# A two-layer decoder on one core: the first layer's expert rows fetched by gathers in token order instead of scattered in slot order

**Profile.** The page is one execution under the profiler, slowest core; times in us unless marked ns, Lnnn a source line. Parts: engine busy times, 40 slices in busy tenths (PEclk is TensorE's granted clock), DMA queues, the critical chain, the costliest instruction groups (busy, mean ns, idle before and its releaser), DMA issues.

```text
span 921.5 us, 21617 instructions
## 1 busy us (share of the span) xinstructions
PE 765.6 (83%) x7545; PEld 490.7 (53%) x7545; DVE 587.2 (64%) x1812; ACT 374.8 (41%) x991; POOL 391.7 (43%) x540
## 2 busy tenths in 40 slices
PE   1899999867999999988839938877799999789990
PEld 0566666655555555545526526554345555457870
DVE  5878888745455677666617657886545575565554
ACT  1344444411455555630004323333477777204440
POOL 4100001104344556887634454553334465643550
PEclk9999999965799999999969967898599999899995
DMA  4990000012662111500019957320101111124437
GB/s 157 424 403 13 2 2 2 2 39 81 204 237 84 24 27 34 174 10 6 3 31 255 279 174 232 91 64 1 35 25 36 37 59 42 58 81 130 153 114 273
DMA packets 71497, 94.47 MB, mean 103 GB/s; under 512 B 12183, under 2 KB 62513, under 8 KB 70240
## 3 DMA queue, kind: packets, MB, share of 16 engines
q1 hardware_dynamic: 63376, 82.10, 27.4%
q0 software_dynamic: 8016, 11.00, 3.6%
HBM read 50.03 MB, written 52.77 MB: 112 GB/s over the span
## 4 chain that ended last, share of the span: by engine, by line
PE 51%; DVE 19%; issue 11%; POOL 8%; DMA 5%; ACT 3%; SPq 2%; POOLq 0%; DVEq 0%; ACTq 0%
PE bank L777 11%; PE bank L824 5%; PE bank L801 4%; PE bank L2099 4%; PE bank L1118 3%; PE bank L1537 3%; POOL xp_dram L1517 2%; DVE c_max L950 2%; DVE a_top L660 2%; PE bank L2112 2%; POOL rstd L448 2%; PE bank L470 2%; PE bank L1142 1%; DVE a_k L683 1%; PE bank L1346 1%
## 5 line engine op out<-in xcount | busy, mean ns | idle before, releaser
L889 ACT ACTIVATE c_e<-bank 128x512 f32<-128x512 f32 x256 | 132.0, 603 | 85.3 <-PE bank L824 57.6
L448 POOL TENSOR_TENSOR rstd<-moments,minus_half 128x1 f32<-128x1 f32 x80 | 47.6, 595 | 189.1 <-DVE moments L442 188.8
L950 DVE TENSOR_REDUCE c_max<-bank 128x2 f32<-128x512 f32 x128 | 83.0, 681 | 66.0 <-PE bank L801 65.9
L777 PE MATMUL bank<-c_e,c_vT 128*32 128x256 f32 x1024 | 70.3, 393 | 4.3 <-DVE c_att L938 4.2
L1517 POOL DMA_INDIRECT xp_dram<-both,m_slot x64 | 63.3, 989 | 22.9 <-issue 18.5
L777 PE MATMUL bank<-c_e,const 128*32 128x256 f32 x1024 | 68.3, 385 | 0.0
L824 PE MATMUL bank<-c_q,c_k 32*128 32x256 f32 x512 | 62.1, 430 | 4.5 <-DVE c_max L950 4.4
L2189 POOL DMA_INDIRECT back_dram<-c_e,t_to x39 | 37.9, 972 | 40.3 <-DVE t_to L2143 28.5
L590 ACT ACTIVATE a_pT<-bank 76x512 f32<-76x512 f32 x64 | 32.7, 590 | 50.6 <-PE bank L520 50.6
L1029 POOL TENSOR_TENSOR c_q<-c_qm,c_mx 128x512 f32<-128x512 f32 x16 | 20.2, 1265 | 75.8 <-ACT c_mx L911 75.8
L777 PEld LDWEIGHTS bank<-c_e,c_vT 128*32 128x32 f32 x1024 | 27.5, 110 | 42.3 <-issue 31.1
(11 more groups left out here) (293 smaller groups left out, 1807.7 us busy)
## 6 DMA issues: line engine op xcount, KB each, us to landing
xp_dram<-c_e SPq DMA_DIRECT2D x8, 2048.0 KB, 23.0
both<-back_dram SPq DMA_DIRECT2D x24, 512.0 KB, 4.2
back_dram<-both SPq DMA_DIRECT2D x16, 512.0 KB, 4.6
wgu<-in_W_gu SPq DMA_DIRECT2D x32, 256.0 KB, 4.0
d_x<-xp_dram SPq DMA_DIRECT2D x39, 128.5 KB
c_vT_in<-in_contextT SPq DMA_DIRECT2D x32, 128.0 KB, 2.2
wdn<-in_W_down SPq DMA_DIRECT2D x32, 128.0 KB, 5.0
xp_dram<-both SPq DMA_DIRECT2D x5, 536.0 KB, 4.7
```

The source lines that it names most:

```text
L448: nc.gpsimd.tensor_tensor(rstd[:, bass.ds(b, 1)], moments[:, b, 1:2], minus_half[:, 0:1], ALU.pow).then_inc(ready or rstd_ready, 1)
L777: mm = nc.tensor.matmul(bank[32 * j:32 * j + 32, pv, den * D:den * D + D], w, c_e[:, b % 2, par, j, half * D:half * D + D], start=(par == ...
L889: nc.scalar.activation(c_e[:, b % 2, par, j, :], bank[:, banks[j], :], ACT.Exp, scale=scale).then_inc(cross["e_ready"], 1)
L950: nc.vector.tensor_reduce(c_max[:, t % 2, 0, :, at:at + 1], bank[:, ring0(t, 8 * par + j), :].rearrange("p (a m) -> p a m", a=2), AX.X, AL ...
```

**Old kernel.**

| | before |
|---|---|
| median of 3 runs | 925.93 us |
| profiled execution, its time | 923.31 us |
| its span | 921.5 us |
| PE busy | 765.6 us (83%) |
| DVE busy | 587.2 us (64%) |
| ACT busy | 374.8 us (41%) |
| POOL busy | 391.7 us (43%) |
| PE idle between the last product of the shared expert and the first turn of an expert's rows | 15.55 us |

**Task.**

```python
def _L0_ffn(hidden_states, router_w, e_bias, W_gate, W_up, W_down, shared_gate, shared_up, shared_down):
    # T = 2048 tokens of D = 256, E = 32 experts, K = 4, C = 80 slots for each expert
    x = hidden_states.reshape(T, d)
    topk_idx, topk_w = _router(x, router_w, e_bias)
    expert_flat = topk_idx.reshape(-1)
    w_flat = topk_w.reshape(-1)
    tok_flat = jnp.repeat(jnp.arange(T, dtype=jnp.int32), K)
    sort_ix = jnp.argsort(expert_flat)
    e_sorted, tok_s, w_s = expert_flat[sort_ix], tok_flat[sort_ix], w_flat[sort_ix]
    counts = jnp.zeros(E, jnp.int32).at[e_sorted].add(1)
    group_start = jnp.concatenate([jnp.zeros(1, jnp.int32), jnp.cumsum(counts)[:-1]])
    pos = jnp.arange(T * K, dtype=jnp.int32) - group_start[e_sorted]
    valid = pos < C
    dest = e_sorted * C + jnp.where(valid, pos, 0)
    slots_token = jnp.zeros(EC, jnp.int32).at[dest].add(jnp.where(valid, tok_s, 0))
    slots_w = jnp.zeros(EC, w_s.dtype).at[dest].add(jnp.where(valid, w_s, 0.0))
    Xp = x[slots_token].reshape(E, C, d)
    G = jnp.einsum('ecd,edi->eci', Xp, W_gate)
    U = jnp.einsum('ecd,edi->eci', Xp, W_up)
    Y = jnp.einsum('eci,eid->ecd', jax.nn.silu(G) * U, W_down)
    Yf = Y.reshape(EC, d) * slots_w[:, None]
    out = jnp.zeros((T, d), x.dtype).at[slots_token].add(Yf)
    shared = jax.nn.silu(x @ shared_gate.T) * (x @ shared_up.T) @ shared_down.T
    return (out + shared).reshape(b, s, d)

def reference(x, ctx, ...):                      # x, ctx: (16, 128, 256) float32
    x = x + _L0_attn(_layernorm(x), ...)
    x = x + _L0_xattn(_layernorm(x), ctx, ctx)
    x = x + _L0_ffn(_layernorm(x), ...)
    x = x + _L1_attn(_layernorm(x), ...)
    x = x + _L1_xattn(_layernorm(x), ctx, ctx)
    x = x + _L1_ffn(_layernorm(x), ...)
    return x
```

**Modification.** The normalised rows are stored to DRAM in token order, one store for each batch. Each rank is split into its low four bits and the rest: DVE makes a one-hot row of 16 for the low part (`low_rows`) and one of 5 for the high part, GpSimd multiplies the latter by the token's number and by its weight (`mark_rows`), and TensorE adds the products of both over all tokens (`place_rows0`). The result holds, for each slot of each expert, its token and its weight. From it DVE takes the indices of 20 gathers (`index_rows`) and, after five more products (`slot_table0`), the weights and the destinations (`slot_rows`). A gather brings 128 rows, 16 slots of each of eight experts, and one turn puts them into place for these eight experts. The steps after the last batch of the cross-attention are written out in a new order. The array in slot order, its zeroing and its loads are gone.

```diff
+        low_ones = [[x[:, :, :].rearrange("p a b -> p (a b)").rearrange("p (e l) -> p e l", l=LO) for x in (m_sig, m_hid)]
+                    + [m_hT[:, :, :, :].rearrange("p a t c -> p (a t c)").rearrange("p (e l) -> p e l", l=LO),
+                       wgu[:, EX1].rearrange("p t i -> p (t i)").rearrange("p (e l) -> p e l", l=LO)],
+                    [back_in[:, b * 512:b * 512 + 512].rearrange("p (e l) -> p e l", l=LO) for b in range(RG)]]
+        marks = [[x.rearrange("p (g q e h) -> p g q e h", g=EX0 // EXG, q=2, h=HI) for x in y] for y in (
+            [flat[:, 320 * b:320 * b + 320] for b in range(3)]
+            + [m_hc[:, :, :].rearrange("p a b -> p (a b)")[:, 0:320]],
+            [back_in[:, 2048 + 320 * b:2368 + 320 * b] for b in range(RG)])]
+        high_ones = back_in[:, 3328:3968].rearrange("p (b e h) -> p b e h", b=RG, h=HI)
+        r_dest, r_wt = (m_hidT[:, t, :].rearrange("p (b e) -> p b e", b=RG) for t in range(KT))
+        r_low, r_high = (wdn[:, EX1, 128 * i:128 * i + 128].rearrange("p (b e) -> p b e", b=RG) for i in range(2))
...
+        r_masked = flat[:, 0:320].rearrange("p (a e h) -> p a e h", e=EXG, h=HI)
+        r_token = flat[:, 320:320 + GATHERS].rearrange("p (g h) -> p g h", h=HI)
+        r_none = flat[0:CAP, 352:384].rearrange("p (g e) -> p g e", e=EXG)
+        r_index = sb("r_index", [128, GATHERS], U32)
+        m_placed_at = bank[:, 0, 0:320].rearrange("p (a e h) -> p a e h", e=EXG, h=HI)
+        m_table = bank[0:CAP, 3, 0:64].rearrange("p (g q e) -> p g q e", q=2, e=EXG)
...
             elif part == 5:
                 dve.wait_ge(m_hot_ready, g + 1)
-                seq(tt(r_t[:, :, :, :], r_hot[:, :, :, :],
-                       r_own[:, :, :].unsqueeze(2).to_broadcast([128, RG, TOP0, EX0]), ALU.mult))
-                seq(nc.vector.tensor_reduce(r_w[:, :, :], r_t[:, :, :, :], AX.X, ALU.add))
-                seq(nc.vector.tensor_reduce(r_sum[:, :], r_w[:, :, :], AX.X, ALU.add))
+                await_count(dve, m_mark_ready, 2 * RG * g)
+                count.did(tt(folded[2], r_hot[:, :, 2, :], r_hot[:, :, 3, :], ALU.add))
+                seq(tt(r_wt, r_chosen[:, :, :], r_own[:, :, :], ALU.mult))
+                count.did(nc.vector.scalar_tensor_tensor(folded[3], folded[2], 2.0, folded[1], ALU.mult, ALU.add))
+                seq(nc.vector.tensor_reduce(r_sum[:, :], r_wt, AX.X, ALU.add))
+                count.did(nc.vector.scalar_tensor_tensor(
+                    r_dest, folded[3], float(NB * T),
+                    table("token")[:, RG * g:RG * g + RG].unsqueeze(2).to_broadcast([128, RG, EX0]), ALU.mult, ALU.add))
                 seq(ts(r_sum[:, :], r_sum[:, :], 1e-20, None, ALU.add))
                 seq(nc.vector.reciprocal(r_sum[:, :], r_sum[:, :]))
                 seq(ts(r_sum[:, :], r_sum[:, :], 2.5, None, ALU.mult))
-                count.did(tt(rows[:, at, D:D + TOP0], r_w[:, :, :],
-                             r_sum[:, :].unsqueeze(2).to_broadcast([128, RG, TOP0]), ALU.mult))
+                count.did(tt(r_wt, r_wt, r_sum[:, :].unsqueeze(2).to_broadcast([128, RG, EX0]), ALU.mult))
+                seq(ts(folded[0], r_chosen[:, :, :], -float(NB * T), float(NB * T), ALU.mult, ALU.add))
             elif part == 6:
                 dve.wait_ge(m_rank_in_psum, g + 1)
-                tt(r_t[:, :, :, :], r_hot[:, :, :, :], m_ranks.unsqueeze(2).to_broadcast([128, RG, TOP0, EX0]),
-                   ALU.mult).then_inc(r_taken, 1)
+                seq(tt(r_pos[:, :, :], folded[0], m_ranks, ALU.add))
+                seq(ts(r_part[:, :, :], r_pos[:, :, :], LO - 1, None, ALU.bitwise_and))
+                nc.vector.tensor_copy(r_low, r_part[:, :, :]).then_inc(r_taken, 1)
                 seq(nc.vector.tensor_reduce(r_all[:, :], r_chosen[:, :, :].rearrange("p b e -> p e b"), AX.X, ALU.add))
                 seq(tt(r_seen[:, :], r_seen[:, :], r_all[:, :], ALU.add))
             else:
                 dve.wait_ge(r_taken, g + 1)
-                seq(nc.vector.tensor_reduce(rank, r_t[:, :, :, :], AX.X, ALU.add))
-                count.did(ts(over, rank, float(CAP), DROPPED, ALU.is_ge, ALU.mult))
-                seq(nc.vector.scalar_tensor_tensor(slot.rearrange("p b k -> p (b k)"),
-                                                   r_pick[:, :, :].rearrange("p b k -> p (b k)"), float(CAP),
-                                                   rank.rearrange("p b k -> p (b k)"), ALU.mult, ALU.add))
-                seq(tt(slot, slot, over, ALU.add))
-                seq(ts(rows[:, at, D + 2 * TOP0:ROW], slot, 1.0, None, ALU.add))
-                ts(m_slot[:, at, :], slot, float(SLOTS), None, ALU.min).then_inc(m_slot_ready, 1)
+                if g == 0:
+                    dve.wait_ge(back_zero, 16 * NB)
+                await_count(dve, m_mark_ready, 2 * RG * g)
+                seq(ts(r_pos[:, :, :], r_pos[:, :, :], 4, None, ALU.logical_shift_right))
+                seq(nc.vector.tensor_copy(r_high, r_pos[:, :, :]))
+                tt(high_ones, r_high.unsqueeze(3).to_broadcast([128, RG, EX0, HI]),
+                   table("iota32")[:, 0:HI].unsqueeze(1).unsqueeze(2).to_broadcast([128, RG, EX0, HI]), ALU.is_equal
+                   ).then_inc(m_high_ready, 1)
+        def index_rows(dve):
+            count = dve_chain
+            dve.wait_ge(m_placed, NB // RG)
+            nc.vector.tensor_tensor(r_masked, m_placed_at,
+                                    table("lane").unsqueeze(1).unsqueeze(3).to_broadcast([128, 8, EXG, HI]),
+                                    ALU.mult).then_inc(m_slots_ready, 1)
+            dve.wait_ge(m_slots_ready, 1)
+            count.did(nc.vector.tensor_reduce(
+                r_token, r_masked.rearrange("p (g q) e h -> p g q h e", q=2)[:, :, 0], AX.X, ALU.add))
+            count.sync(dve)
+            count.did(nc.vector.tensor_scalar(r_index[:, :], r_token.rearrange("p g h -> p (g h)"), float(NB * T - 1), None,
+                                              ALU.add))
+            count.sync(dve)
+            nc.vector.tensor_scalar(r_index[:, :], r_index[:, :], NB * T - 1, None,
+                                    ALU.bitwise_and).then_inc(m_slots_ready, 1)
...
+        def slot_rows(dve):
+            count = dve_chain
+            dve.wait_ge(m_placed, NB // RG + 1)
+            count.did(nc.vector.tensor_copy(d_w[:, :].rearrange("p (g e) -> p g e", e=EXG), m_table[:, :, 1, :]))
+            count.did(nc.vector.tensor_scalar(r_none, m_table[:, :, 0, :], 0.0, float(NOWHERE), ALU.is_equal, ALU.mult))
+            count.sync(dve)
+            nc.vector.scalar_tensor_tensor(d_to[:, :].rearrange("p (g e) -> p g e", e=EXG), m_table[:, :, 0, :], -1.0, r_none,
+                                           ALU.add, ALU.add).then_inc(d_to_ready, EX0 // 2)
...
-        def send_slots(pool, b):
-
-            if b == 0:
-                pool.wait_ge(slots_zero, 16 * 14)
-                pool.wait_ge(back_to_ready, 1)
-            pool.wait_ge(m_slot_ready, b // RG + 1)
-            pool.wait_ge(m_h_ready, b + 1)
-            for k in range(TOP0):
-                pool.indirect_dma_start(
-                    out=xp_dram, out_offset=bass.IndirectOffsetOnAxis(ap=m_slot[:, b, k:k + 1], axis=0),
-                    in_=rows[:, b, :], in_offset=None, bounds_check=SLOTS - 1,
-                    oob_is_err=False).then_inc(rows_sent, 16)
+        def turned_at(n):
+            g, h = (n + EXG - 2) // EXG, (n - 2) % EXG
+            return HI * g + h if n >= 2 and h < HI and 1 <= g < EX0 // EXG else None
+        def turn_gathered(pe, k):
+            pe.wait_ge(e_in[k % 3], 16 * (k // 3 + 1))
+            await_count(pe, d_xT_ready, k - 1)
+            if k == 0:
+                pe.wait_ge(m_slots_ready, 1)
+            if k == 1:
+                pe.wait_ge(d_to_ready, EX0 // 2)
+            for t in range(KT):
+                mm = nc.tensor.transpose(bank[:, TURNED[k % 2], t * 128:(t + 1) * 128],
+                                         e_x[:, k // HI % 3, k % HI, t * 128:(t + 1) * 128], ident)
+            mm.then_inc(d_xT_in_psum, 1)
+        def keep_gathered(act, k):
+            act.wait_ge(d_xT_in_psum, k + 1)
+            await_count(act, d_gu_in_psum, EXG * (k // HI - 1))
+            at = LO * (k % HI)
+            nc.scalar.copy(e_xT[:, k // HI % 2, :, :, at:at + LO],
+                           bank[:, TURNED[k % 2], 0:D].rearrange("p (t e l) -> p t e l", t=KT, l=LO)
+                           ).then_inc(d_xT_ready, 1)
 
         def expert_tensor(pe):
             def step(n, u, uses):
-                if live(n, 0, EX0):
-                    pe.wait_ge(d_x_in[n // 2 % XBUF], 16 * (n // 2 // XBUF + 1))
-                    await_count(pe, d_xT_ready, n)
-                    for t in range(KT):
-                        mm = nc.tensor.transpose(bank[:, 0, t * CAP:(t + 1) * CAP],
-                                                 e_x[0:CAP, n // 2 % XBUF, n % 2, t * 128:(t + 1) * 128],
```

(210 more changed lines are left out.)

141 lines of the change are left out of this document (61 added, 80 removed).

**Effect.** The kernel now needs 1.6% more time.

The kernel took 938.89 us (median of 4 runs, 937.33 to 940.02) beside 923.88 us for the kernel before in the same comparison: a ratio of 1.0162, with a 95% interval of 1.0129 to 1.0194. It is slower, by about 15 us, where the forecast was 917 us (907 to 928). The profiled execution took 937.33 us.

The account below looks back on a forecast made before the run. The prediction took GpSimd to bound the kernel, by its scatters before and its scatters and late gathers after. An expert start 2 to 3 us sooner and a stage 6 us shorter gave about 9 us: 917 us, range 907 to 928.

Parts of the forecast that it names:

- the products that make the table: TensorE, for each group of four batches: 16 products of 80 columns, about 1.8 us.
- an idle of 15.5 us: TensorE's idle before the experts: only 2 to 3 us come back, first expert product near 475 instead of 477.6.
- 128x96 x6, 0.75 us: Profile row read as six TensorE products of 96 columns in 0.75 us, used to size the table's products.
- The end of the table: Last group's table, after the router: ends near 453 us, with the index near 455.
- The forecast's own way to the other side: Tail: DVE's router, comparisons and shared expert slip as one queue; expert stage 12 us later, gathers compete with weight loads, 931 us.
- The gathers ahead of the stage: After the index near 455: five gathers at 1.28 us, landed near 463, hidden under the shared expert's last products.
- The marks on GpSimd: Eight small multiplications on GpSimd for each group of four batches, estimated at 5 us.
- 6 us shorter: Expert stage: GpSimd's 54 us of issues against some 61 before, so another 6 us gained.
- 9 us of row loads: Expert stage: two loads of rows from DRAM on the chain, 4.99 and 4.22 us, go away.
- GpSimd's issues, 54 us: Expert stage's new bound: 32 scatters and ten late gathers at 1.28 us each on GpSimd.

**Why the prediction was wrong.**

The forecast was 917 us and faster with a chance of 0.66; it came out at 938.89 us, 1.6% slower.

- **The main cause: the products that make the table took about 24 us of TensorE's time ahead of the experts, where the forecast had 7.** They stand in the one stream that decides when the experts start, and they replace an idle of 15.5 us. The forecast let 2 to 3 us of that idle come back; 13.2 us were lost instead. With three of four products left out, the stretch from the shared expert's second product to the first expert product fell from 84.1 to 68.9 us, and the kernel to 926.46 us.
- **The term was mis-sized twice.** The forecast read "128x96 x6, 0.75 us" as six products. They are three: each float32 product has two records in the trace, as the 16 products of a group do (x32). A product of 80 columns then costs 0.22 us (16 in 3.5 us), about the pace of one with 96. It isn't the 80 columns that are paid for: a pair of the shared expert's products is eight of 512 columns in 7.07 us, 0.88 us each, and at that pace 80 columns would be 0.14 us, an estimate. What fills the time is the 128 columns that are loaded for each product: weight loads are busy 4.00 us of 4.00 in the table's products, and 1.51 of 4.00 in a window of the shared expert's. On this bears the Trainium skill, page "TensorE: Matmul & The Clock Gate", section "LDWEIGHTS": a load takes the number of its columns divided by 1.2, in nanoseconds, whatever the rows. That is 107 ns for 128 columns, an estimate of 0.21 us for a product's two loads; at the 2.4 GHz level the trace agrees with 0.22. At the 1.2 GHz level it shows 0.43, twice the estimate, and there the measurement decides.
- **The second error was the clock.** The forecast had every product at full rate. The granted clock had fallen to 0.50 in the sparse stretch between the last turns and the router, and it stayed there through 13.7 us in which the products kept TensorE wholly busy; it came back in the shared expert's products behind them. The fourth group ran at 0.50 as well, after a wait. At full rate the four groups would be 14 us (four times 3.5; they took 14.3 with the three reorderings that end this list, all at the 2.4 GHz level), so 10 of the 24 us are the clock's. With the first two groups moved behind the shared expert's next two products, and the same work, they took 7.1 us together, and the kernel 932.37 us. The shared expert's products next to them lost more: pairs took 9.29 and 8.60 us instead of 7.07.
- **The chain behind the router was slower than forecast, for another reason.** The end of the table was put near 453 us and came at 469.4. The forecast's own way to the other side, an expert stage 12 us late and 931 us, came near that size (the first expert product came at 490.4 instead of 475), but it feared for DVE's queue. In fact DVE waited for TensorE, 7.87 us for the last ranks, which stood behind two products of the shared expert. With these ranks taken ahead of those two products, and nothing else changed, the table ended at 459.9, the kernel took 929.9 us and the stretch 74.9 us. So the order of TensorE's stream, not DVE's work, made some 9 of these 16 us.
- **The gathers ahead of the stage were forecast rightly.** They began at 471.7 and not at 455, as the table was late, but they run while TensorE ends the shared expert, and the first turn waits for none. The marks on GpSimd were put at 5 us, with no row of before behind the figure, and took 5.17.
- **The expert stage was to be 6 us shorter and stayed the same, 61 us against 60.** The forecast took 9 us of row loads out of the chain, but TensorE had worked on beside them and stood still for only 0.97 us. It then added up GpSimd's issues, 54 us, as the new bound, and missed their order: five gathers early in the stage pushed the scatters back, the next five came at 519.2, TensorE stood 4.12 us for the first of them, and the clock fell behind that wait. With the third set issued ahead of the stage, in GpSimd's idle time, the stage took 55 us and the kernel 934.01 us. That this is so near 54 is luck: with five gathers moved out GpSimd's issues in the stage add up to only 47 us, while TensorE is busy for 52.5 of the 55.1 us and waits for no gather. TensorE's own work sets the stage, not GpSimd; the place of the gathers lost the gain.
- **What the change is worth without these losses** shows where the three reorderings (these two groups later, the last ranks sooner, the third set of gathers sooner) stand together: 918.61 us, ratio 0.9925 (0.9894 to 0.9955), with the same 64 products and 20 gathers. So the idea of the forecast, that a table on TensorE is cheaper than 64 scatters, holds. What failed is the time of the products in the order in which they were put.

Not tried: the products on their own, without the router beside them. Why the clock stays down in them stays open; it is told only as the windows show it.

**What to carry to other kernels.**

Work that is put into an idle stretch of an engine is not free when it stands in the stream that ends the stretch: add it up at the rate of the clock that the engine has there, and look at the windows just ahead for what that clock is. Count products by their weight loads, not by their few columns, and know how many records one product leaves before dividing a row's time by its count. In an in-order stream, place what starts a long chain (ranks, the next gathers) ahead of work that nobody waits for; two such moves, and one of the table's products behind work that had brought the clock back, were together worth 2.4% here. A load on the chain that ended last is worth only as much as the engine behind it stood still for it.

**What the hardware showed that was not expected.**

Being busy without a gap did not bring the clock back: through 13.7 us of table products the granted clock was 0.50, with PE and weight loads both at 4.00 us of 4.00. The same products do not bring it down either: behind the shared expert's products they ran at 1.00 for 7.1 us. Where they came right behind the sparse stretch the fall could still reach into them: with the last ranks taken sooner their first product was issued at 415.41, and the granted clock was 0.94 from 414 to 416 and 0.50 from 416 to 418.

The gathers, of 128 rows of 1 KB each, cost GpSimd as much as the scatters that they replace: 1.00 us each and a new one every 1.3 to 1.6 us, beside 0.97 and 1.28 us for a scatter. There are 20 instead of 64.
